# Turned attention outputs: copied by ScalarE, divided and combined by GpSimd instead of VectorE

## The diff under test

ScalarE copies the turned output from PSUM to SBUF (`oturned`, in the place of three rows of `route`). GpSimd then takes the sums to the power of -1 and multiplies; for the second map of A3 it multiplies by the scalar and adds the first map, in two operations, where VectorE used one. The bank is free once ScalarE's copy is done. TensorE's turns behind A2 wait for GpSimd's product, those behind A3 for its addition. GpSimd goes through the sets' maxima and outputs in the order of the plan. `mturned` moves into the place of `gate_rows`, and the constant -1 is a new tile.

```diff
--- before.py
+++ after.py
@@ -238,9 +238,11 @@
         mcol = sb("mcol", [P, SLOTS * NT, 2])
         negm = sb("negm", [P, SLOTS * NT])
         mrest = sb("mrest", [SLOTS * NT, P])
-        mturned = sb("mturned", [SLOTS * NT, P])
+        mturned = gate_rows[0:SLOTS * NT, :]
         mpart = sb("mpart", [SLOTS * NT, 2, 3, P], BF16)
+        oturned = route[:, 0:3, :].rearrange("p k n -> p (k n)")
         rz = sb("rz", [P, TPC, SLOTS, 1])
+        minus = sb("minus", [P, 1])
         heads = sb("heads", [P, A2.out_cols + A3.out_cols])
         headmask = sb("headmask", [P, 32])
         featmask = sb("featmask", [HALF, 2 * C])
@@ -472,9 +474,41 @@
                 for m in range(a.maps):
                     load(m, DUOS, HEADS // HALVES, 0, slice(0, SEQ), "a3_ld2")
 
-        def maxima_transfers(pool, a):
-            for i, (unit, qc) in enumerate(a.sets):
-
+        def output(pool, a, j):
+
+            per_half = P // (SLOTS * a.width)
+            placed = otok[:, 0:a.groups // per_half * a.qtiles * P].rearrange("p (h q f) -> p h q f", q=a.qtiles, f=P)
+            n, (unit, qc), w_ = a.name, a.sets[j], a.width
+            group, m = divmod(unit, a.maps)
+            src = oturned[:, 0:a.otiles * a.out_cols].rearrange("p (t n d) -> p t n d", t=a.otiles, n=SLOTS)
+            pool.wait_ge(s(n + "_oread"), j + 1)
+            at = group % per_half * SLOTS * w_
+            dst = placed[:, group // per_half, a.otiles * qc:a.otiles * (qc + 1), at:at + SLOTS * w_]
+            half = ohalf[:, m, :].rearrange("p (t f) -> p t f", t=OT)
+            weight = rz[:, 0:a.otiles]
+            pool.tensor_tensor(weight, src[:, :, :, w_:w_ + 1], minus[:].unsqueeze(2).unsqueeze(3).to_broadcast([P, a.otiles, SLOTS, 1]), ALU.pow
+                               ).then_inc(s(n + "_orz"), 1)
+            pool.wait_ge(s(n + "_orz"), j + 1)
+            pool.tensor_tensor((dst if a.causal else half).rearrange("p t (n d) -> p t n d", d=w_), src[:, :, :, 0:w_],
+                               weight.to_broadcast([P, a.otiles, SLOTS, w_]), ALU.mult).then_inc(s(n + "_odiv"), 1)
+            if not a.causal and m == 1:
+
+                pool.wait_ge(s(n + "_odiv"), j + 1)
+                pool.wait_ge(s("lam_done"), 1)
+                pool.tensor_tensor(half, half, small[:, 25:26].unsqueeze(2).to_broadcast([P, OT, SLOTS * w_]), ALU.mult).then_inc(s("odiff"), 1)
+                pool.wait_ge(s("odiff"), group + 1)
+                pool.tensor_tensor(dst, half, ohalf[:, 0, :].rearrange("p (t f) -> p t f", t=OT), ALU.add).then_inc(s(n + "_odone"), 1)
+
+        def side_work(pool, a):
+            for kind, x in a.rows_before + [x for items in a.rows_beside for x in items]:
+                if kind == "max":
+                    maximum(pool, a, x)
+                elif kind == "out":
+                    output(pool, a, x)
+
+        def maximum(pool, a, i):
+            unit, qc = a.sets[i]
+            for _ in range(1):
                 pool.wait_ge(s("att_mcopy"), a.after("mcopy") + i + 1)
                 if i >= 2:
                     pool.wait_ge(s(f"{a.name}_mld{i % 2}"), 16 * 6 * (i // 2))
@@ -881,7 +915,7 @@
             value_products(pe, A2, lambda t: hF[:, t * P:(t + 1) * P], w(2, "v"), C)
             pe.wait_ge(s("ld_const"), 64)
             attention_products(pe, A2)
-            pe.wait_ge(s("a2_oread"), len(A2.ends))
+            pe.wait_ge(s("a2_odiv"), len(A2.ends))
             for c in range(NCH):
                 for t in range(TPC):
                     last = pe.transpose(ps[:, 4 + c % 2, t * P:(t + 1) * P], o_tile(A2, TPC * c + t, 0), ident[:])
@@ -1045,6 +1079,13 @@
                 act.activation(side(j % 2)[:, 0:a.qwidth], ps[:, AV_BANK, 0:a.qwidth], ACT.Copy).then_inc(s(n + "_ocopy"), 1)
 
 
+            def copy_turned(j):
+                act.wait_ge(s(n + "_oturn"), j + 1)
+                if j:
+                    act.wait_ge(s(n + "_odiv"), j)
+                size = a.otiles * a.out_cols
+                act.activation(oturned[:, 0:size], ps[:, TURN_BANK, 0:size], ACT.Copy).then_inc(s(n + "_oread"), 1)
+
             def copy_max(i):
                 act.wait_ge(s("att_mturn"), a.after("mturn") + i + 1)
                 if i:
@@ -1065,6 +1106,8 @@
                 for kind, i in a.rows_beside[k]:
                     if kind == "max":
                         copy_max(i)
+                    elif kind == "out":
+                        copy_turned(i)
                 if a.ended_at(k) is not None:
                     copy_out(a.ended_at(k))
 
@@ -1247,40 +1290,15 @@
                     dve.tensor_reduce(negm[:, 0:a.mrows], mcol[:, i % 2 * a.mrows:(i % 2 + 1) * a.mrows, 0:pc + 1], AX.X, ALU.max,
                                       negate=True).then_inc(s("att_neg"), 1)
 
-            per_half = P // (SLOTS * a.width)
-            placed = otok[:, 0:a.groups // per_half * a.qtiles * P].rearrange("p (h q f) -> p h q f", q=a.qtiles, f=P)
-
-            def output(j):
-                (unit, qc), w_ = a.sets[j], a.width
-                group, m = divmod(unit, a.maps)
-                src = ps[:, TURN_BANK, 0:a.otiles * a.out_cols].rearrange("p (t n d) -> p t n d", t=a.otiles, n=SLOTS)
-                dve.wait_ge(s(n + "_oturn"), j + 1)
-                if j >= 1:
-                    dve.wait_ge(s(n + "_oread"), j)
-                weight = rz[:, 0:a.otiles]
-                link(dve.reciprocal(weight, src[:, :, :, w_:w_ + 1]))
-                at = group % per_half * SLOTS * w_
-                dst = placed[:, group // per_half, a.otiles * qc:a.otiles * (qc + 1), at:at + SLOTS * w_]
-                half = ohalf[:, m, :].rearrange("p (t f) -> p t f", t=OT)
-                dve.tensor_tensor((dst if a.causal else half).rearrange("p t (n d) -> p t n d", d=w_), src[:, :, :, 0:w_],
-                                  weight.to_broadcast([P, a.otiles, SLOTS, w_]), ALU.mult).then_inc(s(n + "_oread"), 1)
-                if not a.causal and m == 1:
-
-                    dve.wait_ge(s(n + "_oread"), j + 1)
-                    dve.scalar_tensor_tensor(out=dst, in0=half, scalar=small[:, 25:26],
-                                             in1=ohalf[:, 0, :].rearrange("p (t f) -> p t f", t=OT),
-                                             op0=ALU.mult, op1=ALU.add).then_inc(s(n + "_odone"), 1)
-
-            row_work = {"piece": piece, "out": output}
             for kind, x in a.rows_before:
-                if kind in row_work:
-                    row_work[kind](x)
+                if kind == "piece":
+                    piece(x)
             for part in amid:
                 part()
             for items in a.rows_beside:
                 for kind, x in items:
-                    if kind in row_work:
-                        row_work[kind](x)
+                    if kind == "piece":
+                        piece(x)
 
         @block.vector
         def _(dve):
@@ -1348,6 +1366,7 @@
 
             dve.memset(hT[:, 0:1], 0.0)
             dve.memset(mhalf[:], -0.5)
+            dve.memset(minus[:], -1.0)
             link(dve.memset(ones[:], 1.0))
             for c in range(NCH):
                 dve.wait_ge(s("ld_x"), 16 * NCH)
@@ -1644,7 +1663,8 @@
             dve.tensor_copy(x_own[0:1, OT, :], ps[0:1, 3, 0:C])
             dve.wait_ge(s("lam_exp"), 1)
             link(dve.tensor_tensor(small[:, 24:25], small[:, 23:24], small[:, 22:23], ALU.subtract))
-            link(dve.tensor_scalar(small[:, 25:26], small[:, 24:25], -LAMBDA_INIT, None, ALU.add))
+            dve.tensor_scalar(small[:, 25:26], small[:, 24:25], -LAMBDA_INIT, None, ALU.add).then_inc(s("lam_done"), 1)
+            dve.wait_ge(s("lam_done"), 1)
 
 
             def front_maxima():
@@ -1733,7 +1753,7 @@
             for c in range(NCH):
                 rsqrt(var_made(LN["in0"], NCH) + c, slice(TPC * c, TPC * (c + 1)))
             rsqrts("a1", "y1", "b1", "a2")
-            maxima_transfers(pool, A2)
+            side_work(pool, A2)
             rsqrts("b2")
 
             rsqrts("a3")
@@ -1744,7 +1764,7 @@
                 for i, op in enumerate((ALU.subtract, ALU.add)):
                     pool.tensor_tensor(rotated(2 * n + i), arr(n % 2)[:, 2 * i * CH:2 * i * CH + rope_width(n)],
                                        arr(n % 2)[:, (2 * i + 1) * CH:(2 * i + 1) * CH + rope_width(n)], op).then_inc(s("roped"), 1)
-            maxima_transfers(pool, A3)
+            side_work(pool, A3)
             rsqrt(var_made(len(LN), 0), slice(0, OT + 1))
```

## What the kernel has to compute

```python
# layer 2
scores = jnp.einsum('bhqd,bhkd->bhqk', q, k) * scale
scores = scores + alibi_bias(H, L)[None]
attn = jax.nn.softmax(scores, axis=-1)
ctx = jnp.einsum('bhqk,bhkd->bhqd', attn, v)
...
# layer 3
lam = (lam1 - lam2 + lambda_init).astype(x.dtype)
probs = jax.nn.softmax(attn1, axis=-1) - lam * jax.nn.softmax(attn2, axis=-1)
out = jnp.einsum('bhij,bhjd->bhid', probs, v)
```

## Baseline

| | us |
|---|---|
| median of 3 runs (lowest, highest) | 663.43 (659.47, 665.59) |
| the profiled execution | 657.08 |
| its span, slowest core (all cores) | 655.3 (644.2 to 655.3) |
| busy: PE, DVE, ACT, POOL | 477.7, 387.2, 242.3, 107.7 |
| chain of waits, share of the span: PE, DVE, POOL, ACT | 42%, 21%, 8%, 7% |

### Profiler output for the unedited kernel

The page is one execution under the profiler, slowest core; times in us unless marked ns, Lnnn a source line. Parts: engine busy times, 40 slices in busy tenths (PEclk is TensorE's granted clock), DMA queues, the critical chain, the costliest instruction groups (busy, mean ns, idle before and its releaser), DMA issues.

```text
span 655.3 us, 8720 instructions; the slowest of 8 cores (644.2 to 655.3 us)
## 1 busy us (share of the span) xinstructions
PE 477.7 (73%) x3380; PEld 224.3 (34%) x3380; DVE 387.2 (59%) x785; ACT 242.3 (37%) x362; POOL 107.7 (16%) x196
## 2 busy tenths in 40 slices
PE   2923756759662289898879699999746549989774
PEld 2411423347231144433323454444323212323222
DVE  4898464644553278877720455555595648989303
ACT  3510332220030045566666222222134016777652
POOL 1022111110100134220220100000031202524300
PEclk9956578768975579999987879999976557999777
DMA  8400003906038600000000625000017930000000
GB/s 218 112 1 0 1 0 59 277 2 107 26 114 179 93 2 5 3 1 3 2 3 1 199 54 180 0 1 0 17 39 235 159 49 2 3 1 2 3 2 8
DMA packets 26192, 35.39 MB, mean 54 GB/s; under 512 B 5134, under 2 KB 19158, under 8 KB 25870
## 3 DMA queue, kind: packets, MB, share of 16 engines
q1 hardware_dynamic: 23078, 34.67, 22.3%
q0 software_dynamic: 3072, 0.16, 0.3%
HBM read 27.39 MB, written 7.27 MB: 53 GB/s over the span
## 4 chain that ended last, share of the span: by engine, by line
PE 42%; DVE 21%; issue 10%; DMA 9%; POOL 8%; ACT 7%; SPq 2%; POOLq 0%; ACTq 0%; DVEq 0%
PE ps L666 6%; DVE mcol L1241 5%; PE ps L903 4%; PE ps L912 4%; PE ps L914 4%; PE ps L648 4%; DMA qs<-mpart 4%; POOL qs L496 4%; ACT work L1063 4%; PE ps L623 2%; DVE stats L1302 2%; DMA kd<-work 2%; DVE xn L1313 2%; DMA work<-gates 1%; PE ps L786 1%
## 5 line engine op out<-in xcount | busy, mean ns | idle before, releaser
L1241 DVE TENSOR_REDUCE mcol<-ps 128x2 f32<-128x1024 f32 (+3 forms) x160 | 163.5, 1061 | 63.5 <-PE ps L607 34.9
L1063 ACT ACTIVATE work<-ps 128x1024 f32<-128x1024 f32 (+3 forms) x160 | 142.0, 897 | 117.1 <-PE ps L648 65.9
L666 PE MATMUL ps<-work 128*32 128x256 f32 (+2 forms) x1216 | 96.9, 395 | 2.2 <-ACT xn L1045 1.7
L648 PE MATMUL ps<-qs,ks 51*128 51x256 bf16 (+2 forms) x448 | 63.3, 329 | 40.6 <-DMA qs<-mpart 32.4
L623 PE MATMUL ps<-ks,qs 48*128 48x512 bf16 (+4 forms) x320 | 63.0, 399 | 17.8 <-DVE mcol L1241 7.3
L1715 POOL TENSOR_TENSOR rstd<-var,mhalf 128x4 f32<-128x4 f32 (+1 forms) x21 | 21.7, 1034 | 277.7 <-DVE var L1308 231.3
L648 PEld LDWEIGHTS ps<-qs,ks 51*128 51x128 bf16 (+1 forms) x448 | 17.0, 96 | 103.8 <-issue 48.6
L496 POOL DMA_DIRECT2D qs<-mpart x96 | 49.7, 525 | 4.7 <-POOL mpart L489 4.7
L706 PE MATMUL ps<-ident,xn 128*128 128x128 f32 x72 | 19.8, 433 | 29.8 <-DVE xn L1313 29.0
L1581 DVE TENSOR_TENSOR work<-work,ps 128x512 f32<-128x512 f32 x32 | 21.9, 686 | 32.6 <-PE ps L914 29.4
L1185 ACT ACTIVATE work<-ps 128x512 f32<-128x512 f32 x32 | 18.9, 597 | 59.1 <-PE ps L912 59.0
(11 more groups left out here) (257 smaller groups left out, 642.9 us busy)
## 6 DMA issues: line engine op xcount, KB each, us to landing
work<-gates SPq DMA_DIRECT2D x22, 256.0 KB, 6.5
work<-in_vpad SPq DMA_DIRECT2D x2, 2048.0 KB, 14.8
w<-in_w SPq DMA_DIRECT2D x1, 3072.0 KB, 23.9
kd<-work SPq DMA_DIRECT2D x6, 384.0 KB, 3.1
ks<-kd SPq DMA_DIRECT2D x4, 576.0 KB, 15.2
kd<-work SPq DMA_DIRECT2D x6, 256.0 KB, 3.4
work<-in_wmod SPq DMA_DIRECT2D x1, 1152.0 KB
work<-in_rope SPq DMA_DIRECT2D x1, 1024.0 KB, 6.2
```

The source lines that it names most:

```text
L648: last = pe.matmul(ps[:, 2 * a.buffer[use] + half, j * a.qwidth + f:(j + 1) * a.qwidth], ks[rows, at, (kt + j) * P:(kt + j + 1) * P], q_st ...
L666: last = pe.matmul(ps[row:row + STRIP, AV_BANK, lo:hi], v[:, unit // a.maps, kt + j, sl], pslots[:, k % PSLOTS, sl % HALVES, j * a.qwidth ...
L1063: act.activation(pslots[:, k % PSLOTS, :, f:CH], ps[:, buffer:buffer + 2, f:CH], ACT.Exp).then_inc(s(n + "_exp"), 1)
L1241: dve.tensor_reduce(columns[:, i % 2, :, duo, qt % a.otiles, pc], ps[:, buffer:buffer + 2, 0:keys], AX.X, ALU.max).then_inc(s(n + "_mx"), 1)
```

## On the chip

The kernel now needs 1.5% more time.

| | before | after |
|---|---|---|
| median, us (executions) | 662.18 (4) | 671.49 (4) |
| lowest to highest | 659.47 to 665.59 | 670.38 to 672.37 |
| the profiled execution | 657.08 | 672.37 |
| its span, slowest core | 655.3 | 670.6 |

The ratio is 1.0151 (95% interval 1.0102 to 1.0200): the kernel is slower by 9.3 us of median.

What follows compares the result with a forecast made beforehand. Engines take turns in the two attentions, the chain mostly through TensorE and ScalarE. Ends +4.2, ScalarE +2, VectorE -2.5 give +3.7 us, less one for transfer waits: 666 us, range 659 to 671.

Steps and rivals of the forecast that it cites:

- the price of GpSimd's power: GpSimd's divisions at each attention's last output: estimated at 1.25 us for 8 and 1.65 for 16, 0.05 us an element.
- the matmuls behind a longer pause: TensorE's work after each attention's last output: the prediction named no slowdown and gave it no cost.
- The ends: Last output of each attention, nothing beside it: +2.3 us in the second attention, about +1.9 in the first, +4.2 together.
- The rest of the sum: Other parts of the last outputs: copy 0.35 us, products 0.45 or operations 0.42 each, hand-overs 0.4.
- VectorE's return: About 10 us of busy time leaves VectorE; 2 to 3 us returned in the first attention, entered as -2.5 us.
- the waits of the transfers: Waits for the maxima's transfers, 6.2% of the chain: a freer VectorE brings them forward, -1 us.
- ScalarE's copies in the middle: 16 added copies of about 0.4 us on ScalarE delay the exponentials behind them, some +2 us in all.
- GpSimd's work in the middle: Divisions and products between transfers of the maxima, where GpSimd idles over 6 us: hidden, no cost except at attention ends.
- The way to the other side: 14 hidden outputs ahead of VectorE's maxima each return 0.5 to 1 us, 10 in all: 656 us; faster by over 1%: 0.12.

## Looking back

### Why the prediction was wrong

The direction was right, the size was not: 666 us forecast, with 671 as the upper bound, and 671.49 measured.

The main cause of the outcome is the last output of each attention. (Each of the two attentions makes its output in eight sets of heads and queries, so there are 16 outputs.) Nothing runs beside the last one: from the end of ScalarE's copy of the last set, TensorE does no more than turn that set, and then waits until the divided output is there. That pause grew from 1.81 to 4.97 us behind layer 2's attention and from 1.73 to 4.29 us behind layer 3's, 5.7 us together. With these two outputs alone given back to VectorE the ratio to the kernel before was 0.9992 (0.9951 to 1.0033); with these two alone moved to ScalarE and GpSimd it was 1.0145 (1.0102 to 1.0188), like the whole change's 1.0136 on the same chip.

Two steps of the prediction failed: the price of GpSimd's power, which made the ends too cheap, and the matmuls behind a longer pause, which were given no cost. A third, the time that a relieved VectorE was to return, did not show in the runs. Step by step:

- *The ends, forecast +4.2 us: mechanism right, mis-sized.* They cost 5.7 us in pauses. The term that was off is GpSimd's power. It was priced from two points, 0.98 us for 128x3 and 1.03 for 128x4, as 1.65 us for 128x16 and 1.25 for 128x8. It took 2.92 and 1.67, so 0.16 us for each further element of a partition, not 0.05. With a product in its place (0.22 us; the outputs are then not divided) the pauses fell to 2.29 and 2.86 us and the kernel to a ratio of 1.0052. The rest of the sum held: the copy was 0.28, each operation of 128x128 0.40 to 0.45.
- *What follows the pauses was not in the sum.* TensorE's granted clock fell to 0.5, its lower level of 1.2 GHz, in the longer pause. Behind layer 3's attention four transposes took 1.12 us at that level, against 0.65 where the clock was still full, and from the turn to the last power of variances it took 6.70 us on all eight cores, against 5.15 to 6.45 before. The mean loss is 1.0 us there, 0.5 us behind layer 2's attention, where four of eight cores had the lower clock before the change too, and 0.4 us in the last stretch. The Trainium skill (TensorE: Matmul & The Clock Gate, Part 1) says that an idle TensorE falls back to 1.2 GHz; the trace agrees.
- *VectorE's return, forecast -2.5 us and -1 for the waits of the transfers: not seen.* VectorE lost 8 us of busy time, but with 14 of the 16 outputs moved the kernel stood at 0.9992 of before. On cores at full clock, sets 1 to 3 of layer 2's attention took 11.0, 10.6 and 10.5 to 11.1 us with the outputs on GpSimd and 11.0, 10.6 and 10.5 to 11.2 with VectorE, and the attention from its first maxima to the last copy 149.7 us in the mean of four cores, against 149.3 of eight. The forecast also gave back time that the maxima's transfers are waited for; their share of the chain was no smaller after the change (9.4%, where it had been 6.2% on one core and up to 11.7% on others).
- *ScalarE's copies in the middle, forecast +2 us: not seen as a cost of their own.* The same 0.9992 covers them. They took 0.28 to 0.29 us, 4.6 us of busy time in all. Together, the middle was forecast at -1.5 us and measured at -0.5. The interval, -3.3 to +2.2, still holds the forecast, but the executions with the 14 outputs moved had a higher mean clock (0.817 against 0.810); between cores of like clock the middle cost about 1 us (659.6 against 658.7 us, 654.8 against 653.8). How much of that is copies, and whether a return on VectorE lies under it, was not separated.
- *GpSimd's work in the middle, forecast as hidden: right.* It takes up to 3.3 us of an output there, and was idle again for 2.1 us or more before each next set's maxima.
- *The way to the other side,* 656 us by outputs that stand ahead of VectorE's maxima, did not come: the sets are no shorter without them.

Accounted for are 5.7 us of pauses and 1.8 us behind them, 7.5 of the 8.6 us by which the mean span grew (656.8 to 665.4). The remaining 1 us is about what the middle cost between cores of like clock; it is also within what executions differ by, and so is left open. Against the +2.7 us of the forecast, the ends bring 1.5 us more, the stretches behind them 1.8, and the return that did not come 1.5. The 15 us between the two profiled executions overstate the change: the one before was faster than any other execution of that kernel, with a full clock on every core between 250 and 270 us, and the one after had 0.81 on all eight.

### What to carry to other kernels

Before work is moved to an idle engine, look at the last instance of it: where the pipeline ends, it stands alone, and its whole latency counts, hand-overs included, while the relief elsewhere may count for nothing. Moving fourteen of sixteen outputs gained nothing that was measured and may have cost 1 us; moving the last two alone cost 8.4 us, about as much as moving all. A price for a new size has to be read from a row of near that size, and a pause of TensorE is priced with the slower matmuls behind it.

### What the runs showed of the hardware

- GpSimd's power took 0.98 us for 128x3, 1.03 for 128x4, 1.67 for 128x8 and 2.92 for 128x16: so the step between the two smallest sizes does not tell the growth of the larger ones. A product of the same 128x16 took 0.22 us. VectorE's reciprocal of 128x16 took 0.26. The powers of 3 and 4 have another exponent (-0.5) and other operands, so that the step from 4 to 8 is not of size alone.
- A product of 128x128 took 0.40 us on GpSimd from SBUF and 0.29 on VectorE from PSUM, 1.4 times. The Trainium skill (GPSIMD Engine Reference, section 3.1) has GpSimd at 1.96 times VectorE for an addition of 2048 elements a partition; at this size the gap was smaller. The sources lie in different memories, so size alone is not shown to be the reason.
- TensorE's granted clock showed 0.81, beside its levels of 0.5 and 1.0, for some 40 us at the start of layer 2's attention (about 240 to 283 us) and in shorter stretches between 120 and 215 us, on 8 cores, 4, 2, 6 and 6 in five profiled executions and on none in that of the kernel before, always by pairs (0 and 1, 2 and 3, ...). In it the second and the third set of that attention took 0.8 and 0.7 us longer (11.8 and 11.3 against 11.0 and 10.6). A core with these stretches had a mean clock of 0.783 to 0.806 over the whole execution, one without them 0.814 to 0.837; in the kernel before, cores up to 0.81 took 658.7 us in the mean and those above it 653.8. That is 5 us, more than half of what the change cost, so kernels are compared between cores of like clock. The Trainium skill (TensorE: Matmul & The Clock Gate, Part 1) has a limiter that puts a whole die at 13/16, which is 0.81; here 0.81 came on one pair of a die and not on the other, in the execution with only the last outputs moved (cores 4 and 5, not 6 and 7), and it ended at about 283 us while TensorE stayed busy over 90% of the time. What sets it off in one execution and not in the next was not found.
